# Attention block scores in two 64-wide halves, with the masks on TensorE

**Profile.** One profiled execution on the slowest core, in us unless ns is written; L12 is line 12 of the kernel. 1 busy time (PEld: TensorE's weight loads), 2 busy tenths in 40 slices (PEclk: granted clock), 3 DMA queues, 4 the chain that ended last, 5 costly groups with the idle time before them and its releaser, 6 DMA issues.

```text
span 492.9 us, 11926 instructions
## 1 busy us (share of the span) xinstructions
PE 398.0 (81%) x3695; PEld 289.3 (59%) x3696; DVE 329.5 (67%) x939; ACT 217.7 (44%) x564; POOL 261.6 (53%) x431
## 2 busy tenths in 40 slices
PE   3548797998889888988886887205999999999993
PEld 1215355555455454554453543105999999999993
DVE  7637666797899698898883873372656656656651
ACT  3412543674666545745652645202334334334330
POOL 6532656577768469676674584430334444444332
PEclk9957989899999889998997997555999999999997
DMA  6295727335546256174386230152111211111100
GB/s 193 69 217 141 170 77 205 75 107 155 110 121 171 54 150 169 32 206 110 119 224 145 73 129 5 43 129 65 35 53 50 62 48 47 59 39 56 55 26 0
DMA packets 50963, 49.24 MB, mean 100 GB/s; under 512 B 7009, under 2 KB 45798, under 8 KB 50928
## 3 DMA queue, kind: packets, MB, share of 16 engines
q1 hardware_dynamic: 47568, 41.95, 32.5%
q0 software_dynamic: 2784, 6.32, 4.0%
q10 hardware_dynamic: 576, 0.53, 0.5%
HBM read 28.44 MB, written 20.53 MB: 99 GB/s over the span
## 4 chain that ended last, share of the span: by engine, by line
PE 47%; DMA 19%; DVE 15%; issue 7%; SPq 5%; POOL 5%; ACT 2%; POOLq 0%; DVEq 0%; ACTq 0%
DMA qst<-q_rows 10%; PE ps_s L892 8%; PE ps_t L892 7%; PE ps_o L903 7%; PE ps_tt L903 7%; DMA qst<-nmh 4%; PE ps_s L733 4%; PE ps_o L770 4%; DVE nmax L1035 3%; PE ps_s L736 3%; PE ps_t L757 2%; SPq L386 2%; POOL rows L471 2%; DMA rows<-xr,rowi 1%; DMA k_rows<-parts_k 1%
## 5 line engine op out<-in xcount | busy, mean ns | idle before, releaser
L460 POOL TENSOR_TENSOR gate<-lnb 128x1 f32<-128x1 f32 x175 | 36.0, 206 | 183.5 <-ACT ex L598 93.0
L598 ACT ACTIVATE ex<-ps_t 128x512 f32<-128x512 f32 x128 | 75.7, 594 | 115.6 <-PE ps_t L757 114.9
L1035 DVE TENSOR_REDUCE nmax<-ps_s 128x4 f32<-128x512 f32 x128 | 87.4, 686 | 49.1 <-PE ps_s L736 48.6
L494 POOL TENSOR_SCALAR_AFFINE_SELECT ex<-ex 128x512 f32<-128x512 f32 x128 | 85.6, 669 | 0.0
L733 PE MATMUL ps_s<-masks 128*128 128x512 bf16 x128 | 53.2, 416 | 28.7 <-DMA qst<-q_rows 21.5
L544 POOL DMA_INDIRECT out<-qst x39 | 52.8, 1353 | 20.7 <-POOL gate L460 13.2
L770 PE MATMUL ps_o<-ex,vaug 128*32 128x128 f32 x1024 | 57.0, 297 | 3.5 <-POOL ex L494 2.0
L757 PE MATMUL ps_t<-qst,kst 98*128 98x256 bf16 x256 | 51.2, 282 | 10.2 <-DMA qst<-nmh 8.8
L736 PEld LDWEIGHTS ps_s<-kst,qst 96*128 96x128 bf16 x512 | 42.8, 104 | 18.7 <-issue 4.6
L736 PE MATMUL ps_s<-kst,qst 96*128 96x128 bf16 x512 | 53.8, 231 | 0.0
L1194 DVE COPY ex<-w 128x1032 f32 x39 | 27.2, 698 | 28.9 <-issue 28.3
(11 more groups left out here) (142 smaller groups left out, 699.9 us busy)
## 6 DMA issues: line engine op xcount, KB each, us to landing
kst<-k_rows SPq DMA_DIRECT2D x16, 384.0 KB, 5.1
qst<-q_rows SPq DMA_DIRECT2D x16, 384.0 KB, 5.7
qst<-rows SPq DMA_DIRECT2D x39, 128.5 KB, 2.0
w<-in_L_ffn_W SPq DMA_DIRECT2D x8, 512.0 KB
k_rows<-parts_k SPq DMA_DIRECT2D x8, 384.0 KB, 2.5
q_rows<-parts_q SPq DMA_DIRECT2D x8, 384.0 KB
ctxb<-in_ctx SPq DMA_DIRECT2D x8, 256.0 KB, 2.9
xin<-in_x SPq DMA_DIRECT2D x8, 256.0 KB, 3.0
```

The source lines that it names most:

```text
L460: return nc.gpsimd.tensor_tensor(gate[:, j:j + 1], lnb[:, 7, 0:1], lnb[:, 7, 0:1], ALU.add)
L494: nc.gpsimd.affine_select(out=e, in_=e, pattern=[[0, UH], [1, L]], compare_op=ALU.is_ge, fill=0.0, base=0, channel_multiplier=-1).then_inc ...
L598: nc.scalar.activation(ex[k % 2][:, u * UH:(u + 1) * UH, :], ps_t[:, u % 2, :].rearrange("p (h l) -> p h l", h=UH), ACT.Exp, scale=SCALE). ...
L1035: nc.vector.tensor_reduce(nmax[k % 2][:, u * UH:(u + 1) * UH], ps_s[:, u % 2, :].rearrange("p (h l) -> p h l", h=UH), AX.X, ALU.max, negat ...
```

**Starting point.**

| what | value |
|---|---|
| time, median of 3 runs | 497.01 us (495.39 to 498.12) |
| span of the profiled execution (it has no time of its own beside it) | 492.9 us |
| busy, share of the span | PE 81%, DVE 67%, POOL 53%, ACT 44% |
| GpSimd masks, L494 and gate L460, whole span | 85.6 us and 36.0 us |
| adds on DVE, L1022, L1029 and L955, window 140 to 260 us | 5.2, 2.7 and 2.2 us |
| score matmuls L736 (96x128 by 128 columns), same window | 23.6 us for 231 |
| chain that ended last, whole span | PE 47%, DMA 19%, DVE 15%, issue 7%, SyncE queue 5%, POOL 5% |

**Reference program.**

```python
q = rotary(layernorm(x) @ Wq.T + bq); k = rotary(ctx @ Wk.T + bk); v = ctx @ Wv.T + bv
scores = einsum('bhqd,bhkd->bhqk', qh, kh) * dh ** (-0.5)
scores = scores - triu(ones((L, L)), 1) * 1e7          # causal
x = x + einsum('bhqk,bhkd->bhqd', softmax(scores), vh).reshape(B, L, D) @ Wo.T + bo
h = x.sum of the first two features, as int, mod 8     # experts h and h+1
x = x + 0.5 * sum over both of relu(layernorm(x) @ W1 + b1) @ W2 + b2
```

**Patch.**

- Each 128x128 block of scores is computed as 64x64 blocks, without the one above the diagonal. Even heads lie at partitions 0 to 49, odd heads at 64 to 113 of the stacks; a matmul for an even head uses rows and columns 0 to 63 of the array, and one for an odd head uses 64 to 127.
- Per unit, the queries-first scores become two mask matmuls of 256 columns (64 rows by 64) and four matmuls each of 64 and of 128 columns. The keys-first scores, formerly two matmuls of 256 columns, get the same ten; the GpSimd masks go.
- Reduce and exponential take 384 columns per unit, not 512. The values of two heads stand block-diagonally, so that the product with them has 8 matmuls of 128 and 8 of 64 columns per step, not 16 of 128, and two transposes follow, not four.
- The maxima are combined and split into two bf16 rows on VectorE before the transpose; ScalarE evacuates the transpose, and four DMAs per step, not two, carry the rows to `qst`.
- The value bias is folded into the output bias. ScalarE evacuates the values in two instructions per group. The sum of the rotary halves and the addition of the output bias move to GpSimd. Tiles of the expert stage get buffers of their own; some memsets go, and four small loads of ones come.

```diff
             def maxima_rows(m, k):
-                sp.wait_ge(nm_split, m + 1)
+                sp.wait_ge(nmT_in_sb, m + 1)
                 b = k % GB
-                for s in range(2):
-                    sp.dma_start(qst[k // GB][PROWS + s:PROWS + s + 1, :, :, b * L:(b + 1) * L],
-                                 nmh[k % 2][:, s, :]).then_inc(nm_rows, 16)
+                for hd in range(2):
+                    at = HALF * hd + HROWS
+                    for f in range(2):
+                        tok = b * L + f * HALF
+                        sp.dma_start(qst[k // GB][at:at + 2, :, tok:tok + HALF],
+                                     nmh[k % 2][f * H:(f + 1) * H, HALF * hd:HALF * hd + HALF]).then_inc(nm_rows, 16)
...
+            def add_halves(g, i):                                  # GpSimd; on VectorE before
+                pool.wait_ge(sin_done, 2 * g + i + 1)
+                if not (known(g) and g == 0):
+                    pool.wait_ge(part0_ready, 2 * g + i - 1)
+                nc.gpsimd.tensor_tensor(rot[i][:], rot1[i][:].rearrange("p b l -> p (b l)"),
+                                        rot2[i][:].rearrange("p b l -> p (b l)"), ALU.add).then_inc(rot_ready, 1)
...
-                    mask(n, k, u)
...
+            def evac_nmT(m, k):                                    # ScalarE, after exp(n, k, 1)
+                act.wait_ge(nmT_ready, m + 1)
+                if not (known(m) and m < 2):
+                    act.wait_ge(nm_rows, 64 * (m - 1))
+                nc.scalar.activation(nmh[k % 2][:], ps_m[0:2 * H, 0:L // 2].bitcast(BF16), ACT.Copy).then_inc(nmT_in_sb, 1)
...
             def scores(m, k, u):
-                mm(bank, bigI[:], maskr[:].rearrange("p h l -> p (h l)"), start=True, stop=False, skip_group_check=True)
-                for j in range(UH):
-                    h = u * UH + j
-                    i = mm(bank[:, j * L:(j + 1) * L], qst[par][0:PROWS, h // 2, h % 2, tok],
-                           kst[par][0:PROWS, h // 2, tok], start=False, stop=(j == UH - 1), skip_group_check=True)
+                for hd in range(2):
+                    r = slice(HALF * hd, HALF * hd + HALF)
+                    mm(bank[r, :, 0::2, :], bigI[r, r], mask_s[r, :, :].rearrange("p j (x c) -> p j x c", x=2),
+                       start=True, stop=False, skip_group_check=True)
+                for j in range(2):
+                    g = 2 * u + j
+                    for of, to, w in ((0, 0, 1), (HALF, 1, 2)):
+                        for hd in range(2):
+                            at = HALF * hd
+                            i = mm(bank[at:at + HALF, j, to:to + w, :].rearrange("p x c -> p (x c)"),
+                                   qst[par][at:at + HROWS, g, tok + of:tok + of + HALF],
+                                   kst[par][at:at + HROWS, g, tok:tok + w * HALF],
+                                   start=False, stop=(j == 1 and of > 0), skip_group_check=True)
...
             def scores_t(n, k, u):
-                for j in range(2):
-                    g = 2 * u + j
-                    i = mm(ps_t[:, u % 2, j * 2 * L:(j + 1) * 2 * L], kst[par][0:MROWS, g, tok],
-                           qst[par][0:MROWS, g, :, tok], start=True, stop=True)
+                for hd in range(2):
+                    r = slice(HALF * hd, HALF * hd + HALF)
+                    mm(bank[r, :, 0:L], bigI[r, r], mask_t[r, :, :], start=True, stop=False, skip_group_check=True)
+                for j in range(2):
+                    g = 2 * u + j
+                    for of, to, w in ((HALF, 0, HALF), (0, HALF, L)):
+                        for hd in range(2):
+                            at = HALF * hd
+                            i = mm(bank[at:at + HALF, j, to:to + w],
+                                   kst[par][at:at + MROWS, g, tok + of:tok + of + HALF],
+                                   qst[par][at:at + MROWS, g, tok + of:tok + of + w],
+                                   start=False, stop=(j == 1 and of == 0), skip_group_check=True)
...
+                for f in range(2):                                 # weigh_v(n, k, v), v = 0, 1
+                    for j in range(HP // SETS):
+                        g = v * (HP // SETS) + j
+                        i = mm(ps_o[j * VW:(j + 1) * VW, v, f * HALF:L], vaug[par][:, b, f, g, :],
+                               ex[k % 2][:, g, (0 if f else HALF):(HALF if f else PW)],
+                               start=(f == 0), stop=(f == 1), skip_group_check=True)
...
             def maxima(m, k, u):
-                nc.vector.tensor_reduce(nmax[k % 2][:, u * UH:(u + 1) * UH],
-                                        ps_s[:, u % 2, :].rearrange("p (h l) -> p h l", h=UH),
+                nc.vector.tensor_reduce(nm3[k % 2][:, 2 * u:2 * u + 2, :].rearrange("p j x -> p (j x)"),
+                                        ps_s[:, u % 2, 0:2 * PW].rearrange("p (x c) -> p x c", c=HALF),
                                         AX.X, ALU.max, negate=True).then_inc(max_done, 1)
+                if u == UNITS - 1:
+                    dve.wait_ge(max_done, UNITS * (m + 1))
+                    tt(nmax[k % 2][:].rearrange("p f g -> p g f"), nm3[k % 2][:, :, 0:2], nm3[k % 2][:, :, 0::2],
+                       ALU.min).then_inc(nmax_ready, 1)
+                    dve.wait_ge(nmax_ready, m + 1)
+                    nc.vector.tensor_copy(nms[k % 2][:, :, 0, :], nmax[k % 2][:]).then_inc(nm0_ready, 1)
+                    dve.wait_ge(nm0_ready, m + 1)
+                    tt(nms[k % 2][:, :, 1, :], nmax[k % 2][:], nms[k % 2][:, :, 0, :], ALU.subtract).then_inc(nm_split, 1)
```

More of the change, by code:

```diff
@@ L48 @@
 HROWS = SLOTS * DH
-PROWS = 2 * HROWS
-MROWS = PROWS + 2
+MROWS = HROWS + 2
+HALF = L // 2
+PW = 3 * HALF
+SETS = 2
 VW = 32
+WH = VW // 2
 E_N, DFF = 8, 512
@@ L89, in build @@
         w_rest = sb("w_rest", [P, 4, D])
-        masks = sb("masks", [P, 3 + UH, P], BF16)
-        cols = sb("cols", [P, 4 + 1 + GB + XW])
+        masks = sb("masks", [P, 8, P], BF16)
+        cols = sb("cols", [P, 5 + 1 + GB + XW])
         row_consts = sb("row_consts", [P, 2 * D + sum(ROW_CONSTS)])
@@ L99, in build @@
         cT = sb("cT", [P, GT])
-        rot1 = sb("rot1", [P, GB, L])
-        rot2 = sb("rot2", [P, GB, L])
+        rot1 = [sb(f"rot1{i}", [P, GB, L]) for i in "kq"]
+        rot2 = [sb(f"rot2{i}", [P, GB, L]) for i in "kq"]
         rot = [sb(f"rot{i}", [P, GT]) for i in "kq"]
@@ L104, in build @@
         parts = [sb(f"parts_{i}", [P, PARTS, GT], BF16) for i in "kq"]
-        qst = [sb(f"qst{i}", [P, HP, 2, GT], BF16) for i in range(2)]
+        qst = [sb(f"qst{i}", [P, HP, GT], BF16) for i in range(2)]
         kst = [sb(f"kst{i}", [P, HP, GT], BF16) for i in range(2)]
-        vaug = [sb(f"vaug{i}", [P, GB, H, VW]) for i in range(2)]
-        ex = [sb(f"ex{i}", [P, H, L]) for i in range(2)]
-        oT = sb("oT", [P, UNITS, L])
+        vaug = [sb(f"vaug{i}", [P, GB, 2, HP, VW]) for i in range(2)]
+        ex = [sb(f"ex{i}", [P, HP, PW]) for i in range(2)]
+        oT = sb("oT", [P, SETS, L])
         attn = [sb(f"attn{i}", [P, H, DH]) for i in range(2)]
         attnT = sb("attnT", [P, L])
-        nmax = [sb(f"nmax{i}", [P, H]) for i in range(2)]
-        nmh = [sb(f"nmh{i}", [H, 2, L], BF16) for i in range(2)]
+        nm3 = [sb(f"nm3{i}", [P, HP, 3]) for i in range(2)]
+        nmax = [sb(f"nmax{i}", [P, 2, HP]) for i in range(2)]
+        nms = [sb(f"nms{i}", [P, 2, 2, HP], BF16) for i in range(2)]
+        nmh = [sb(f"nmh{i}", [2 * H, L], BF16) for i in range(2)]
         rden = [sb(f"rden{i}", [P, H]) for i in range(2)]
@@ L122, in build @@
         bigI, tri, ones = (masks[:, i, :] for i in range(3))
-        maskr = masks[:, 3:3 + UH, :]
+        mask_s, mask_t, ident16 = masks[:, 3:5, :], masks[:, 5:7, :], masks[:, 7, :]
         bcol = cols[:, 0:4]
@@ L127, in build @@
         pad = cols[:, 5 + GB:5 + GB + XW]
-        bvr, bor = row_consts[:, 0:D], row_consts[:, D:2 * D]
+        bvcol = cols[:, 5 + GB + XW:6 + GB + XW]
+        bvb = sb("bvb", [P, P])
+        bor2 = sb("bor2", [P, D])
+        bor = row_consts[:, D:2 * D]
         at0 = [2 * D + sum(ROW_CONSTS[:i]) for i in range(7)]
@@ L158, in build @@
         trow_i = sb("trow_i", [P, NT], I32)
[L160 to L164, removed]
+        xt = [sb(f"xt{i}", [P, XW])[:] for i in range(RING)]
+        w1s = [sb(f"w1s{i}", [P, 2, DFF + FC])[:] for i in range(2)]
+        hid = [[sb(f"hid{i}{e}", [P, FC, P])[:] for e in range(2)] for i in range(2)]
+        xtT = [sb(f"xtT{i}", [P, P])[:] for i in range(2)]
         ps_s = ps("ps_s", [P, 2, UH * L])
@@ L191, in build @@
         set_by_pool = sem("set_by_pool")
+        ones_in = sem("ones_in")
+        place_set = sem("place_set")
+        bv_wide = sem("bv_wide")
+        bvo_ready = sem("bvo_ready")
+        bor_ready = sem("bor_ready")
+        nmax_ready = sem("nmax_ready")
+        s_turn = sem("s_turn")
+        st_turn = sem("st_turn")
         set_by_dve = sem("set_by_dve")
```

(138 more changed lines are left out.)

82 lines of the change are left out of this document (30 added, 52 removed).

**Effect.** Change in run time: +7.3%.

The changed kernel took 531.97 us (530.35 to 536.96), the kernel before, measured beside it, 497.56 us: a ratio of 1.073, with a 95% interval of 1.067 to 1.079. It is 34 us slower; the forecast was 479 us. The profiled execution took 530.50 us, with a span of 528.7 us.

What follows compares the result with a forecast made beforehand. It took TensorE and VectorE both to bound the steps: 1.25 us saved on VectorE less 0.6 given back, 0.65 us a step over about 28 steps, 18 us, so 497 becomes 479 us, range 455 to 505.

Steps and rivals of the forecast that it cites:

- The issues: SyncE queue: two more DMA issues at 0.51 to 0.59 us, 1.1 us a step; with the hop, half counted, 0.6 us.
- the hop: ScalarE step between the maxima and the keys-first scores, before reading query stacks; counted within the 0.6 us a step given back.
- VectorE's relief: VectorE, 86% busy, bounds the steps; shorter reduce and moved adds take about 1.25 us a step off, to 6.25.
- The forecast's strongest way to a loss: TensorE: array halves don't run side by side, a unit streams 2,560 columns; 1.6 us a step, 542 us; slower overall 0.28.
- no saving on TensorE: TensorE: fewer columns but nearly treble score instructions; saving put at a few tenths of a microsecond, nothing counted.
- GpSimd's time: GpSimd: the masks go; its freed time is off the path.

**Why the prediction was wrong.**

The forecast was a gain of 18 us: 1.25 us a step that VectorE saves, less 0.6 us a step for two more DMA issues and a hop over ScalarE, which now carries the transposed maxima out of PSUM before they are sent. The main cause of the measured loss of 34 us is the step from two to four small DMAs per step for the maxima rows, in the SyncE queue, which issued them one after the other at some 0.6 us each. It was shown from both sides: the change with two DMAs per step took 505.7 us, 26 us less; the kernel before with its two DMAs cut into four, and nothing else changed, took 523.5 us, 26 us more than before.

- **The issues were counted at half.** The forecast had two more issues, 1.1 us a step, and the hop, and took half, 0.6 us a step or 17 us, as if half were hidden. Measured, the issues alone cost 26 us, which over the forecast's 28 steps is 0.93 us a step; one took 0.61 us, where the forecast had 0.51 to 0.59. Each issue stands in front of all that the queue does after it in the group: key write, key reading, the next maxima, query write, query reading. With the same four DMAs, two of them issued by ScalarE, the kernel took 514.2 us; so most of it is the queue's time, not the landing.
- **VectorE's relief was counted in full.** This is the step that failed most: 86% busy was read as "bounds the step", and 1.25 us a step as gained, 35 us over 28 steps. The relief happened: VectorE was busy for 288.9 us, not 329.5. But in the kernel before, with VectorE's reduce cut from 685 to 351 ns and nothing else, 43 us of VectorE brought 4.3 us; the wait for the maxima rows rose by 10.6 us instead, and from the first reading of query stacks to the last it took 228.2 us, against 227.2. The groups go at the pace of transfers that one queue issues, and VectorE had been busy beside them. This step is wrong by some 31 us, the count of the issues by 9.
- **The two halves of the array do run side by side.** The forecast's strongest way to a loss, 542 us, came near the measured time by another cause: the two mask matmuls took 0.12 us at full clock, against 0.22 us for as many columns in one. That the forecast counted no saving on TensorE was right: it was busy for 397.9 us, as before (398.0), at a mean granted clock of 0.842 instead of 0.907. Where a group no longer reads stacks, the change is faster: the last three steps, from the maxima's transpose of sequence 28 to that of 31, took 16.4 us instead of 18.8, and from the last reading of query stacks to the end it was 228.9 us instead of 234.9.
- **GpSimd's time was off the path**, as forecast: its busy time fell from 261.6 to 174.5 us, but TensorE had waited for its masks for only 2.0 us in all.
- **Not forecast: a jump back in code.** At the end of the loop over steps TensorE stopped for 7.1 us. With the loop written out the change took 526.2 us, 6 us less; with two DMAs per step, writing it out brought nothing clear of the noise (507.4 us, 1.012 of the kernel before, against 505.7 us, 1.020).

With two DMAs per step the change is still 2.0% (1.2 to 2.9%) slower than before, and the groups are the reason: from the first reading of query stacks to the last they took 247.3 us, 20 us more than before, while what follows took 225.9 us, 9 us less. Why they stay 20 us longer is not shown. The second maxima of a group come to the queue right behind the key reading and took 5.26 us to land, but that explains little: from the start of the key reading they were there after 7.3 us, against 6.5 in the group of the kernel before that issued them later and had them land in 1.95. From key writing to key reading six groups took 29.1 us, against 24.1. Not tested apart are the hop over ScalarE, TensorE's lower granted clock (0.871 in this run, 0.907 before), the jump back (a stop of 5.5 us), and, with two DMAs, the reading of the keys behind the maxima, which brought 7 to 11 us with four.

**What to carry to other kernels.**

Where a group of steps waits on transfers that one queue issues in order, count the queue's items in a period first: here 64 more DMAs of 0.61 us, 39 us of issuing, cost 26 us, though the bytes were the same, and of 43 us taken off an engine at 86% busy a tenth came through. Before counting an engine's saving, look for the wait that ends last in the period, and ask what it would wait for next. A cheap test is to put the suspected cost alone into the kernel before.

**What the runs showed of the hardware.**

- An issue of a DMA of 2 KB took the SyncE queue 0.61 us (610 to 802 ns), and one of 4 KB 0.57 us (502 to 632 ns) in the kernel before and 0.62 us (610 to 798 ns) in the change with two DMAs per step: twice the bytes hardly mattered.
- A small DMA issued 0.1 us behind the reading of the keys (768 KB) took 5.3 to 5.5 us to land. In the changed kernel's last steps, where no stacks are read, it took 1.66 to 1.71 us.
- Matmuls on opposite quarters of the array overlapped, at full clock: eight of 64 and 128 columns, 768 in all, took 0.17 us, where two of 256 columns, 512 in all, took 0.22 us on the whole array.
